# Selection, turn and codes one slot sooner, and the next tile's dense products ahead of the outputs on PE

## The edit

The selection, the turn and the codes of the next tile come one slot sooner. On PE the next tile's dense products stand ahead of the outputs in each slot. In the norm, ACT does the first half of the mixing, the groups are of 1, 3, 4, 4 and 4 tiles, the first tile's similarities, dense products and Gelu come there, and the mixing buffers lie elsewhere in memory. In the last tile ACT makes 9 of 16 places in each slot and DVE the others.

```diff
@@ -192,12 +192,13 @@
     m.hidf = m.hid.rearrange("p c t -> p (c t)")
     m.wqp = m.hidf[:, 0:4096].rearrange("p (g n) -> p g n", g=2 * PH)
     m.keyp = m.hidf[:, 4096:5120].rearrange("p (g n) -> p g n", g=2 * PH)
-    m.mixb2 = [m.hidf[:, 5120 + n * D:5120 + (n + 1) * D] for n in range(8)]
     m.downT = carve(KD, PE_N)
     m.up = carve(NC, D)
     m.wkey = carve(KD, 2 * PH * PKEYS)
     m.xnT = carve(KD, TOK)
-    m.offs = [a.bitcast(BF16).rearrange("p (t a) -> p t a", t=SUB) for a in (carve(P * SUB // 2), m.tokens4[:, :])]
+    offs0 = carve(P * SUB // 2)
+    m.mixb2 = [a[:, n * D:(n + 1) * D] for a in (offs0, m.tokens4) for n in range(4)]
+    m.offs = [a.bitcast(BF16).rearrange("p (t a) -> p t a", t=SUB) for a in (offs0, m.tokens4[:, :])]
     m.iota_hi = m.iotag[:, :, :].rearrange("p j e -> p (j e)")[:, 0:NC * SET // 2].bitcast(BF16)
     m.iota_lo = m.iotap[:, 0:P // 2].bitcast(BF16)
     attf = m.att[:, :, :].rearrange("p n d -> p (n d)")
@@ -249,7 +250,7 @@
 ld_mix0 ld_mix1 ld_mix2 ld_mix3 ld_mix4 ld_mix5 ld_mix6 ld_mix7 mixed
 wgr_ready cond_gate x1_turned smx_ready gate_soft
 xb_turned xbt_copied h1_done h1_relu h2_done h2_relu y1_done ys1_ready bcol1_ready
-wkey_done wkey_copied scaled_n n_turned xn_ready
+wkey_done wkey_copied gates_set half_mixed scaled_n n_turned xn_ready
 sims_done sims_copied sims_taken picked parts_ready packs_ready packs_turned turn_copied coded lo_places lo_made hot_ready g_done weighed_hid
 hid_done gelu_done out0_done out1_done out_added ld_store
 """.split()
@@ -1261,10 +1262,14 @@
 
 
 SIMILAR_AT = (2, 3)
-TURN_AT = 5
-NEXT_QUOTA = (20, 20, 20, 3, 200)
-LATER_QUOTA = (0, 0, 0, 0, 0, 20, 20, 20)
-WEIGHTS_AT = (3, 5, 7, 8, 9, 10, 11, 12)
+TURN_AT = 4
+FIRST_QUOTA = (30, 30, 30, 200)
+NEXT_QUOTA = (20, 20, 3, 200)
+LATER_QUOTA = (0, 0, 0, 0, 20, 20, 20, 20)
+WEIGHTS_AT = (3, 4, 5, 6, 8, 10, 11, 12)
+
+NORMED = (0, 1, 4, 8, 12, 16)
+LAST_ACT = 9
 
 
 def norms_pe(e, m, s):
@@ -1281,9 +1286,12 @@
             q.then_inc(s["wkey_done"], 1)
     e.wait_ge(s["ys1_ready"], GT)
     for i in range(NT):
-        if i == 4 or i == 12:
+        if i == 1:
             for half in range(2):
-                similar_pe(e, m, s, i // 12, half)
+                similar_pe(e, m, s, 0, half)
+        if i == NORMED[-2]:
+            for q in range(NQ):
+                hidden_pe(e, m, s, 0, q)
         e.wait_ge(s["scaled_n"], i + 1)
         if i > 1:
             e.wait_ge(s["xn_ready"], i - 1)
@@ -1300,34 +1308,46 @@
 
     for n in range(2):
         e.wait_ge(s[f"st_ys{n}"], 2 * 16 * YS_STORES[n])
-
-    def group(q):
-        root_act(e, s, m.rms[:, 4 * q:4 * q + 4], 3 + q)
-        for i in range(4 * q, 4 * q + 4):
+    e.wait_ge(s["gates_set"], 1)
+
+    def first_half(i):
+        mix_landed(e, s, i, 0, 1)
+        e.activation(m.att[:, i, :], m.mixb2[(2 * i) % 8], ACT.Copy, scale=m.gate[:, i, 0:1]).then_inc(s["half_mixed"], 1)
+
+    def turned(g):
+        for i in range(NORMED[g], NORMED[g + 1]):
             e.wait_ge(s["n_turned"], i + 1)
             for c in range(KD):
                 x = e.activation(m.xnT[:, c, i * P:(i + 1) * P], m.banks[:, 4 + i % 2, c * P:(c + 1) * P],
                                  ACT.Copy, scale=m.normw[:, c:c + 1])
             x.then_inc(s["xn_ready"], 1)
 
+    def root(g):
+        root_act(e, s, m.rms[:, NORMED[g]:NORMED[g + 1]], 3 + g)
+
+    first_half(0)
     for i in range(NT):
+        if i + 1 < NT:
+            first_half(i + 1)
         e.wait_ge(s["mixed"], NT + i + 1)
         if i > 1:
             e.wait_ge(s["squared"], 2 * NT + i - 1)
         e.activation(m.ys[i % 2][:, :], m.att[:, i, :], ACT.Square, accum_out=m.ssq[:, i:i + 1]).then_inc(s["squared"], 1)
-        if i % 4 == 0 and i:
-            group(i // 4 - 1)
-            if i == 4:
+        if i in NORMED[1:-1]:
+            g = NORMED.index(i) - 1
+            root(g)
+            turned(g)
+            if g == 0:
                 for half in range(2):
                     similar_act(e, m, s, 0, half)
-        if i == 13:
-            for half in range(2):
-                similar_act(e, m, s, 1, half)
-    group(NT // 4 - 1)
+    root(len(NORMED) - 2)
+    for q in range(NQ):
+        gelu_act(e, m, s, 0, q)
+    turned(len(NORMED) - 2)
 
 
 def norms_dve(e, m, s, own, selection):
-    e.tensor_copy(m.gate[:, :, :], m.top8[:, :, 0:TOPK])
+    e.tensor_copy(m.gate[:, :, :], m.top8[:, :, 0:TOPK]).then_inc(s["gates_set"], 1)
 
     def edges():
 
@@ -1340,26 +1360,25 @@
         e.tensor_scalar(m.ident_k, m.ident[:, :], float(PKEYS), None, ALU.mult).then_inc(*own.up())
         e.wait_ge(own.sem, own.n)
 
-    def group(q):
-        e.wait_ge(s["squared"], 2 * NT + 4 * q + 4)
-        scale_sums_dve(e, s, m.rms[:, 4 * q:4 * q + 4], m.ssq[:, 4 * q:4 * q + 4], 1e-5, own)
-        invert_dve(e, s, m.rms[:, 4 * q:4 * q + 4], 3 + q, own)
-        for i in range(4 * q, 4 * q + 4):
+    def group(g):
+        span = slice(NORMED[g], NORMED[g + 1])
+        e.wait_ge(s["squared"], 2 * NT + NORMED[g + 1])
+        scale_sums_dve(e, s, m.rms[:, span], m.ssq[:, span], 1e-5, own)
+        invert_dve(e, s, m.rms[:, span], 3 + g, own)
+        for i in range(NORMED[g], NORMED[g + 1]):
             e.tensor_scalar(m.att[:, i, :], m.att[:, i, :], m.rms[:, i:i + 1], None, ALU.mult).then_inc(s["scaled_n"], 1)
 
     edges()
     for i in range(NT):
-        mix_landed(e, s, i, 0, 1)
-        e.tensor_scalar(m.att[:, i, :], m.mixb2[(2 * i) % 8], m.gate[:, i, 0:1], None, ALU.mult).then_inc(*own.up())
-        e.wait_ge(own.sem, own.n)
+        e.wait_ge(s["half_mixed"], i + 1)
         mix_landed(e, s, i, 1, 1)
         e.scalar_tensor_tensor(m.att[:, i, :], m.mixb2[(2 * i + 1) % 8], m.gate[:, i, 1:2], m.att[:, i, :], ALU.mult, ALU.add
                                ).then_inc(s["mixed"], 1)
-        if i % 4 == 0 and i:
-            group(i // 4 - 1)
-        if i > 4:
+        if i in NORMED[1:-1]:
+            group(NORMED.index(i) - 1)
+        if i >= 4:
             advance(selection, 10)
-    group(NT // 4 - 1)
+    group(len(NORMED) - 2)
 
 
 def norms_sp(e, m, s, io):
@@ -1543,6 +1562,33 @@
 
 
 
+def hidden_pe(e, m, s, i, q):
+    banks = m.banks
+    k = NQ * i + q
+    b = B_HID + k % 2
+    if k == 0:
+        e.wait_ge(s["ld_down"], 16 * SPLIT)
+        e.wait_ge(s["wkey_copied"], 4)
+    e.wait_ge(s["xn_ready"], i + 1)
+    if k > 1:
+        e.wait_ge(s["gelu_done"], k - 1)
+    for h in range(CQ):
+        for c in range(KD):
+            x = e.matmul(banks[:, b, h * P:(h + 1) * P], m.downT[:, c, (CQ * q + h) * P:(CQ * q + h + 1) * P],
+                         m.xnT[:, c, i * P:(i + 1) * P], start=(c == 0), stop=(c == KD - 1))
+    x.then_inc(s["hid_done"], 1)
+
+
+def gelu_act(e, m, s, i, q):
+    banks = m.banks
+    k, slot = NQ * i + q, slice(i % 2 * P, (i % 2 + 1) * P)
+    e.wait_ge(s["hid_done"], k + 1)
+    if i > 1:
+        e.wait_ge(s[f"out{i % 2}_done"], NQ * (i // 2 - 1) + q + 1)
+    e.activation(m.hid[:, CQ * q:CQ * (q + 1), slot], banks[:, B_HID + k % 2, :].rearrange("p (c t) -> p c t", c=CQ),
+                 ACT.Gelu).then_inc(s["gelu_done"], 1)
+
+
 def keyed_pe(e, m, s):
     banks = m.banks
 
@@ -1558,21 +1604,6 @@
                          start=(c == 0), stop=(c == NC - 1))
         x.then_inc(s[f"out{i % 2}_done"], 1)
 
...
     def turn_over(i):
 
         e.wait_ge(s["packs_ready"], i + 1)
@@ -1590,6 +1621,8 @@
     def spread(i, k, tokens):
         n, step = k % 2, NS * i + k
         if tokens[0] == 0:
+            if step == 0:
+                e.wait_ge(s["xn_ready"], NT)
             e.wait_ge(s["hot_ready"], step + 1)
             if step > 1:
                 e.wait_ge(s["weighed_hid"], step - 1)
@@ -1601,18 +1634,18 @@
         if t == SUB - 1:
             x.then_inc(s["g_done"], 1)
 
-    for q in range(NQ):
-        hidden(0, q)
     turn_over(0)
+    for half in range(2):
+        similar_pe(e, m, s, 1, half)
     for i in range(NT):
         for k in range(NS):
             spread(i, k, range(SUB))
+            if i + 1 < NT:
+                hidden_pe(e, m, s, i + 1, k)
             if i > 0:
                 outputs(i - 1, k)
-            if i + 1 < NT:
-                hidden(i + 1, k)
-                if k == TURN_AT:
-                    turn_over(i + 1)
+            if i + 1 < NT and k == TURN_AT:
+                turn_over(i + 1)
             if i + 2 < NT and k in SIMILAR_AT:
                 similar_pe(e, m, s, i + 2, SIMILAR_AT.index(k))
     for q in range(NQ):
@@ -1622,26 +1655,17 @@
 def keyed_act(e, m, s):
     banks = m.banks
 
...
     def place(i, k):
 
         step = NS * i + k
         e.wait_ge(s["coded"], i + 1)
         if step == 0:
+
+            e.wait_ge(s["mixed"], 2 * NT)
             e.wait_ge(s["iotax_ready"], 1)
         if step > 1:
             e.wait_ge(s["lo_made"], step - 1)
-        for t in range(SUB):
+        for t in range(SUB if i + 1 < NT else LAST_ACT):
```

(20 more changed lines are left out.)

## The program it belongs to

```python
x = x + _L0_ffn_ref(_L0_cond_ref(x, mask, cond, ...), ...)      # attention; 8 experts, 2 per token
x = x + _L1_ffn_ref(_L1_cond_ref(x, cond, ...), ...)            # 8 experts of 3 products, 2 per token; then:

def _L1_ffn_ref(x, norm_w, wq, keys, expert_down, expert_up):   # HEADS 8, K 16, NUM_KEYS 64, DIM_KEY 128
    x_norm = x * rsqrt(mean(x * x, -1) + EPS) * norm_w
    q = (x_norm @ wq).reshape(B, T, HEADS, 2, DIM_KEY)
    sim = einsum('bthpd,hkpd->pbthk', q, keys)
    s1, i1 = top_k(sim[0], K)
    s2, i2 = top_k(sim[1], K)
    all_idx = i1[..., :, None] * NUM_KEYS + i2[..., None, :]
    all_scores = s1[..., :, None] + s2[..., None, :]
    final_scores, pk = top_k(all_scores, K)                     # 16 of 4096 experts, per head and token
    final_idx = take_along_axis(all_idx, pk, axis=-1)
    hidden = gelu(einsum('btd,bthkd->bthk', x_norm, expert_down[final_idx])) * relu(final_scores)
    return einsum('bthk,bthkd->btd', hidden, expert_up[final_idx])
```

## The kernel as it stood

| what | before |
|---|---|
| median of 3 runs | 1888.09 us (1883.74 to 1888.74) |
| profiled execution, its own time | 1886.2 us |
| profiled execution, its span | 1885.0 us |
| PE busy | 1608.7 us (85%) |
| DVE busy | 1147.6 us (61%) |
| ACT busy | 999.5 us (53%) |

### Its profile

The page is one execution under the profiler, slowest core; times in us unless marked ns, Lnnn a source line. Parts: engine busy times, 40 slices in busy tenths (PEclk is TensorE's granted clock), DMA queues, the critical chain, the costliest instruction groups (busy, mean ns, idle before and its releaser), DMA issues.

```text
span 1885.0 us, 43980 instructions
## 1 busy us (share of the span) xinstructions
PE 1608.7 (85%) x15760; PEld 1415.0 (75%) x15760; DVE 1147.6 (61%) x5062; ACT 999.5 (53%) x3466; POOL 205.7 (11%) x247
## 2 busy tenths in 40 slices
PE   7876869999964899998647599999998998989988
PEld 3443569999964799998626488888888887888886
DVE  5995531111126223232286789898888898988873
ACT  4885123333322111111136677977878778877875
POOL 0000011111132211110240000000000000000000
PEclk9997579999975899999868699999999999999999
DMA  7000255555544577777360000000000000000000
GB/s 220 12 2 12 91 195 177 187 190 186 187 155 165 198 245 253 251 252 265 102 214 1 2 2 5 5 5 5 5 5 2 5 5 5 5 5 5 5 5 7
DMA packets 91022, 171.51 MB, mean 91 GB/s; under 512 B 7989, under 2 KB 43701, under 8 KB 90422
## 3 DMA queue, kind: packets, MB, share of 16 engines
q1 hardware_dynamic: 83990, 150.07, 23.6%
q0 software_dynamic: 6816, 18.62, 3.2%
HBM read 152.15 MB, written 16.52 MB: 89 GB/s over the span
## 4 chain that ended last, share of the span: by engine, by line
DVE 41%; PE 37%; ACT 7%; issue 3%; DMA 2%; POOL 1%; DVEq 0%; POOLq 0%; ACTq 0%
PE banks L1142 11%; PE banks L890 8%; PE banks L874 7%; DVE att L1693 5%; ACT weights L1645 5%; DVE att L1691 4%; DVE hs L1451 4%; DVE hs L1438 4%; PE banks L1167 4%; DVE weights L1702 4%; DVE ht L1441 3%; DVE hs L1446 3%; DVE hs L1433 2%; DVE weights L1492 2%; DVE att L1686 2%
## 5 line engine op out<-in xcount | busy, mean ns | idle before, releaser
L1557 PE MATMUL banks<-weights 128*128 128x256 f32 x1024 | 277.2, 419 | 38.6 <-DVE weights L1702 38.6
L1572 PEld LDWEIGHTS banks<-weights 128*128 128x128 f32 x2048 | 260.2, 200 | 8.5 <-issue 1.2
L1572 PE MATMUL banks<-weights 128*128 128x128 f32 x2048 | 260.2, 283 | 0.8 <-ACT weights L1309 0.8
L1557 PEld LDWEIGHTS banks<-weights 128*128 128x128 f32 x1024 | 201.6, 207 | 66.6 <-DVE weights L1702 40.3
L1598 PEld LDWEIGHTS banks<-att 128*128 128x128 bf16 x6144 | 211.2, 102 | 51.3 <-DVE att L1693 34.4
L1598 PE MATMUL banks<-att 128*128 128x32 bf16 x6144 | 217.3, 197 | 27.7 <-DVE att L1693 27.7
L1228 ACT ACTIVATE ht<-banks,bcol 128x128 f32<-128x128 f32 x156 | 44.4, 368 | 274.0 <-PE banks L1142 267.6
L942 ACT ACTIVATE ht<-banks,bcol 128x128 f32<-128x128 f32 x312 | 88.9, 368 | 186.0 <-PE banks L890 186.0
L1645 ACT ACTIVATE weights<-iotap,xg 128x128 bf16<-128x128 bf16 x512 | 152.8, 389 | 28.4 <-DVE xg L1534 28.4
L1645 ACT ACTIVATE weights<-iotap,iotag 128x128 bf16<-128x128 bf16 x512 | 152.8, 390 | 27.6 <-DVE iotag L1534 27.6
L1645 ACT ACTIVATE tokens<-iotap,iotag 128x128 bf16<-128x128 bf16 x512 | 152.8, 390 | 0.0
(11 more groups left out here) (241 smaller groups left out, 2498.7 us busy)
## 6 DMA issues: line engine op xcount, KB each, us to landing
weights<-in_w1T SPq DMA_DIRECT2D x39, 1024.0 KB, 5.0
weights<-in_W SPq DMA_DIRECT2D x39, 1024.0 KB, 6.4
weights<-in_W SPq DMA_DIRECT2D x47, 512.0 KB, 3.5
rows_out<-ys SPq DMA_DIRECT2D x78, 128.0 KB, 1.7
weights<-in_w2T SPq DMA_DIRECT2D x8, 1024.0 KB, 11.3
weights<-in_downT SPq DMA_DIRECT2D x4, 1024.0 KB, 5.6
weights<-in_up SPq DMA_DIRECT2D x4, 1024.0 KB, 9.6
weights<-in_xT SPq DMA_DIRECT2D x4, 512.0 KB, 4.2
```

Of the source, the lines that this page charges most:

```text
L1557: x = e.matmul(banks[:, B_OUT + i % 2, 0:D], m.hid[:, c, i % 2 * P:(i % 2 + 1) * P], m.up[:, c, :], start=(c == 0), stop=(c == NC - 1))
L1572: x = e.matmul(banks[:, b, h * P:(h + 1) * P], m.downT[:, c, (CQ * q + h) * P:(CQ * q + h + 1) * P], m.xnT[:, c, i * P:(i + 1) * P], start ...
```

## Expected

PE's 49.5 us was taken to bound each tile, 50.9 us with imperfect meshing. Tiles 39, head 4 + 4 - 5 and last tile 5 sum to 47 us saved, giving 1841 us, between 1824 and 1862 us.

## Measured

The kernel now needs 2.3% less time.

| what | before | after |
|---|---|---|
| median | 1886.13 us (4 runs) | 1843.68 us (4 runs, 1841.20 to 1844.38) |
| ratio, 95% interval | | 0.9774 [0.9757, 0.9790] |
| profiled execution, span | 1885.0 us | 1842.0 us |
| one tile in the steady part | 53.67 us | 51.23 us |

The account below looks back on a forecast made before the run.

Parts of the forecast that it names:

- DVE waits 4.2 us per tile for the places, and the change acts on it: Steady tiles: DVE waits for ACT's places just after the next tile's codes, 31.6 us in 400 us; earlier codes shorten this.
- I expect DVE to wait about 0.5 us: Steady tiles: twenty selection steps and a weighing, some 4 us, cover DVE's wait for places, leaving about 0.5 us.
- The change acts on both waits: Steady tiles: earlier codes cut DVE's 4.2 us wait; dense products ahead of outputs give 2 us covering PE's 2.6 us.
- The tile is set by PE's 49.5 us: Steady tiles: with both waits acted on, PE's busy time of 49.5 us per tile sets the pace.
- 50.9 us per tile and 39 us in 14 tiles: Steady tiles: PE's 49.5 us meshing imperfectly gives 50.9 us, saving 2.8 us in each of 14 tiles, 39 us.
- Head, 3 us of gain: Before the steady tiles: 4 us from earlier dense products, 4 us from mixing moved to ACT, less 5 us for selection.
- The 44 more selection steps: First tile: extra selection steps estimated to cost 5 us, as its slots have waits to fill.
- Tail, 5 us: Last tile: ACT's 4.69 us per slot set the pace; with 9 of 16 places left to it PE does, worth 5 us.

## Review

### Why the time came out as forecast, and which steps did not

The words used here: DVE selects experts, PE turns the result (`turn_over`), ACT copies it, DVE makes codes of it (`code_dve`), ACT makes places of these (`place`), DVE makes one-hot rows of the places and weighs with them, and PE makes the outputs. The dense products (`hidden_pe`) are PE's work for the next tile.

The main cause of the measured 42.5 us, worth 34.5 us of it: DVE makes the codes of the next tile earlier, with twenty selection steps and a weighing between them and the first one-hot rows that need ACT's places. That work takes 4.8 us, as long as ACT's sixteen places. In the kernel before DVE stood idle 4.2 us per tile there; after, it hardly does (0.3 us in 400 us). With selection, turn and codes alone put a slot later, the kernel took 1878.2 us instead of 1843.7 us, and the idle time (36.1 us in 400 us) was back. With the codes alone put back it was back too, and the kernel took 1910.3 us. The granted clock also rose, from 0.95 to 0.98 in the steady part, but it is not the cause: DVE's work is the same, 48.9 and 49.0 us per tile, and its waits for ACT's places account for the shorter tile, 4.2 less 1.8 us for the 2.4 us that a tile lost.

- **"DVE waits 4.2 us per tile for the places, and the change acts on it": right.** That wait fell from 31.6 us to 0.3 us in 400 us.
- **"I expect DVE to wait about 0.5 us": wrong.** It waits 1.8 us per tile, at another point of the tile. Moving the turn moved ACT's copy of its result ahead of a group of places that DVE needs first, and ACT stood 4.3 or 5.6 us at the copy. With the copy one group of places later the kernel took 1819.5 us and a tile 49.4 us. With the codes put back and the turn left early, both waits stood in a tile and the kernel took 1910.3 us, 24 us more than before: the early turn taken alone costs time, the early codes pay for it. Of the 1.8 us some 0.65 us is the clock: in every second tile the turn runs at a lower granted clock (0.59 against 1.00), its first group takes 1.89 us and not 1.07 us, DVE waits 2.58 us and not 1.28 us, and it is 51.8 us and not 50.6 us to the next turn.
- **"The change acts on both waits": wrong for PE.** The dense products ahead of the outputs bring nothing that can be measured: 1844.6 us with the old order, 1843.7 us with the new one; and 1878.9 against 1878.2 us with the codes late. PE's 2.6 us ahead of the outputs were real, but PE was not what the tile waited for. With the codes late, the new order took that wait from 22.2 to 2.7 us in 400 us, and the wait for the end of DVE's selection, ahead of the turn, rose from 8.2 to 27.3 us. With the codes early, the wait ahead of the turn is 22.7 us with either order, and the order only moves some 6 us between the outputs and the spreads.
- **"The tile is set by PE's 49.5 us": wrong.** Before, PE and DVE looked equally full, 49.5 and 48.5 us per tile by two windows of 100 us; over 12 whole tiles they are 49.2 and 48.9 us. PE's share was partly matmuls at a lower clock: the outputs took 418 ns each in the kernel before and 379 ns after, and the granted clock was 0.95 and 0.98. For the same work PE is busy 47.6 us per tile after. DVE is the one that sets the pace: with ACT's copy later its waits are nearly gone, it is busy 48.9 us of a tile of 49.4 us, and PE 47.1 us.
- **50.9 us per tile and 39 us in 14 tiles: near, by two errors against each other.** The tile takes 51.2 us, 2.45 us less, and the slot is worth 34.5 us. The forecast was PE's 49.5 us and 1.4 us of room for imperfect meshing; in the trace it is DVE's 49.0 us of work and 2.25 us of its idle time. That the two come near each other is luck: the room stood in for a wait that I had not seen.
- **Head, 3 us of gain: wrong, it is 1.7 us of loss** up to the first weighing of tile 1, by the traces. The last root came 2.8 us sooner (981.73 against 984.51 us; forecast 4). From there to the first codes it took 21.7 us instead of 23.8 us, 2.1 us less (forecast 4): as forecast, six of the eight groups of dense products stood behind that root and its Gelu, and they took 13.9 us. The 44 more selection steps cost 1.7 us, not 5, because most of them filled waits: 0.9 us lie ahead of the first weighing, and between the first weighings of tile 0 and tile 1 it is 0.8 us, with DVE busy 55.3 us instead of 49.0 us, in 60.8 us instead of 60.0 us. What I had not counted is tile 1's similarities, which now stand between ACT's first two groups of places: one group of four matmuls on PE and ACT's copies around it, 4.9 us on the path between the first codes and the first weighing. No run isolates these; they are read from the two traces alone.
- **Tail, 5 us: too small.** With all places left to ACT in the last tile the kernel took 1854.1 us, so the split is worth 10 us. ACT's 4.69 us per slot stood against PE's 3.34 us (1.53 for the spread, 1.81 for the outputs), and 8 times 1.35 us is 10.8 us, which the rows of before would have given. The near match is partly luck: 1.7 us of the 10 us lie behind the slots, where the last 72 output matmuls took 17.32 us with all places on ACT, behind pauses of PE and with a granted clock of 0.60 at first, and take 15.64 us at full clock with the split.

The time was within 3 us in part by luck, because the terms missed on both sides: 4 too much in the tiles, 5 too much at the head, 5 too little at the end. The gain was 4.5 us short of the 47 us, and the kernel before took 1886.1 us beside this result and not the 1888.1 us that the forecast set out from. What is left open is how much of the 4.9 us at the head would go if tile 1's similarities stood elsewhere; it was not tried. The parts of the gain do not add up exactly either: with order, selection, turn and codes all put back, the new head and tail were worth 6 to 7 us, where a head of -1.7 us and a split of 10 us would give 8 us.

### What to carry to other kernels

Where two engines are both over 90% busy, ask of each wait whether it only moves when it is removed: here PE's wait ahead of the outputs moved to another meeting with DVE, while removing DVE's wait shortened the tile. When a step is moved one slot sooner, follow it on every engine: each has a fixed order, and a copy that waits for another engine must not stand ahead of work that a third engine needs sooner. Moving part of such a chain can cost more than it saves: with selection and turn early but the codes late the kernel took 1910.3 us. The fastest kernel here (1819.5 us) has selection, turn and codes a slot sooner, but the copy between them still behind the places that DVE needs first.

### What the hardware showed

A granted clock of 1.00 is the upper of TensorE's two levels, 2.4 GHz; a window with less held some time at the lower one, 1.2 GHz. In the kernel before it was 0.66 in a window of 3.35 us with PE's wait ahead of the outputs, and eight output matmuls took 3.39 us behind a wait of 2.50 us, where other eight took 1.97 us. After, in the same view, the wait is ahead of the turn, the clock is 0.68 in its window, and the turn's first group takes 1.89 us:

```profile
1419.00:1422.20 3.20, 1.39 (x14) 1.39 (x15) 3.17 (x5) 0.00 (x0) 0.00 (x0) 0.68 0.00 0
1422.20:1425.40 3.20, 3.20 (x66) 3.20 (x65) 3.20 (x22) 1.11 (x4) 0.00 (x0) 0.78 0.02 5
```

With only the codes put back, a wait of the same length was followed by the same group in 1.07 us, at a granted clock of 1.00:

```profile
1456.18 1.07 PE L1614 MATMUL banks<-iotap,ybias 128*128 128x128 bf16 x16 [2.81 <-DVE weights L1540]
```

The changed kernel shows the same from one tile to the next. Its turns at 1420.82 and 1472.67 us both come behind 2.81 us of idle time, and the seven groups of matmuls ahead of that start at the same distances from the turn to 0.01 us. The first turn ran at a granted clock of 0.59 and the second at 1.00; turns of 1.89 and 1.07 us for the first group alternate through the steady part. So an idle time of 2.8 us is followed by the lower level in one tile and not in another, and neither the length of the pause nor the work in the 15 us ahead of it tells which. In this kernel that is worth 1.3 us in every second tile, because ACT's copy and DVE's one-hot rows wait for the turn.
